# A fused two-layer attention, FFN and expert kernel: paired 32-row max products, keys by DMA transposes, results kept in PSUM, new orders

**Trace summary.** The page is one execution under the profiler, slowest core; times in us unless marked ns, Lnnn a source line. Parts: engine busy times, 40 slices in busy tenths (PEclk is TensorE's granted clock), DMA queues, the critical chain, the costliest instruction groups (busy, mean ns, idle before and its releaser), DMA issues.

```text
span 1232.5 us, 27848 instructions
## 1 busy us (share of the span) xinstructions
PE 1122.8 (91%) x10033; PEld 805.9 (65%) x10033; DVE 1043.8 (85%) x2728; ACT 836.8 (68%) x1685; POOL 695.4 (56%) x827
## 2 busy tenths in 40 slices
PE   4498889999999898998899999999989999999998
PEld 3476656666767575665767567576757666767676
DVE  6778897998989899899798989999998988878553
ACT  2144567777877686777678667777867777867655
POOL 3222235557564747567374746748474747476775
PEclk9699999999999999999899999999999999999999
DMA  6222205022312111121302112221211122020100
GB/s 197 53 48 48 63 5 87 4 48 59 73 28 52 30 32 43 44 51 39 59 13 58 31 38 44 54 61 29 54 34 30 24 52 43 1 52 4 40 10 9
DMA packets 151400, 53.67 MB, mean 44 GB/s; under 512 B 116833, under 2 KB 150625, under 8 KB 150881
## 3 DMA queue, kind: packets, MB, share of 16 engines
q1 hardware_dynamic: 149248, 47.82, 18.5%
q10 hardware_dynamic: 2016, 4.08, 0.9%
HBM read 24.73 MB, written 4.19 MB: 23 GB/s over the span
## 4 chain that ended last, share of the span: by engine, by line
PE 57%; DVE 28%; ACT 6%; issue 3%; SPq 2%; POOL 2%; DMA 1%; POOLq 0%; DVEq 0%; ACTq 0%
PE py L783 11%; PE pg L773 3%; PE pa L597 3%; DVE moe L1363 3%; DVE q_st L1202 3%; PE pg L775 3%; PE pg L774 3%; PE pu L773 3%; PE pu L775 3%; PE pu L774 3%; PE pa L633 3%; DVE xn L1251 2%; PE pb L680 2%; ACT probs L849 2%; DVE h L1272 2%
## 5 line engine op out<-in xcount | busy, mean ns | idle before, releaser
L1000 POOL TENSOR_TENSOR moe<-moe 128x512 f32<-128x512 f32 x256 | 329.9, 1292 | 299.4 <-ACT moe L931 179.2
L783 PEld LDWEIGHTS py<-wd_s,moe 128*128 128x128 f32 x1856 | 236.4, 192 | 26.5 <-issue 3.9
L783 PE MATMUL py<-wd_s,moe 128*128 128x128 f32 x1856 | 250.1, 278 | 3.0 <-ACT side L927 1.7
L915 ACT ACTIVATE tg<-pg 128x512 f32<-128x512 f32 x232 | 139.9, 603 | 86.3 <-PE pg L775 84.1
L1202 DVE TENSOR_REDUCE q_st<-pa 128x4 f16<-128x480 f32 x256 | 168.0, 656 | 24.8 <-PE pa L597 23.0
L1363 DVE SCALAR_TENSOR_TENSOR moe<-tg,pg 128x512 f32<-128x512 f32 x232 | 157.5, 679 | 30.4 <-ACT tg L915 28.0
L849 ACT ACTIVATE probs<-pa 120x512 f32<-120x512 f32 x256 | 139.3, 602 | 26.2 <-PE pa L623 25.9
L931 ACT ACTIVATE moe<-pu 128x512 f32<-128x512 f32 x232 | 140.1, 604 | 19.7 <-PE pu L775 16.7
L597 PE MATMUL pa<-kbd,qht 128*128 128x480 f16 x256 | 95.5, 373 | 17.4 <-DVE q_st L1202 13.9
L773 PE MATMUL pg<-x4h,wg_h 128*128 128x512 f16 x232 | 89.3, 385 | 14.2 <-DVE moe L1363 12.7
L955 POOL TENSOR_SCALAR xn<-x,lnm,lnr 128x128 f32<-128x128 f32 x192 | 97.2, 518 | 2.6 <-POOL lnr L950 0.7
(11 more groups left out here) (198 smaller groups left out, 2663.9 us busy)
## 6 DMA issues: line engine op xcount, KB each, us to landing
kbd<-kht SPq DMA_DIRECT2D x512, 3.8 KB
xin<-in_x SPq DMA_DIRECT2D x16, 256.0 KB, 3.1
xres<-in_x SPq DMA_DIRECT2D x16, 256.0 KB, 3.0
out_x<-acc SPq DMA_DIRECT2D x16, 256.0 KB, 2.6
ctxt_a<-in_ctx_t SPq DMA_DIRECT2D x16, 240.0 KB, 3.2
ctxt_b<-in_ctx_t SPq DMA_DIRECT2D x16, 240.0 KB, 3.3
ctxn_b<-in_ctx SPq DMA_DIRECT2D x16, 240.0 KB, 4.1
wd_s<-in_wd ACTq DMA_DIRECT2D x1, 1024.0 KB, 8.8
```

Source lines behind the costliest of these rows:

```text
L783: mm = pe.matmul(moe_y(g, e)[:, j, :], hu[:, u % 3, j * S:(j + 1) * S], wd_s[:, u, :], start=(half == 0 and j == 0), stop=(half == 1), ski ...
L915: act.activation(tg[:, u % 2, 0:wide], moe_bank("g", g, u)[:, 0:wide], ACT.Tanh, scale=0.5 / WSCALE)\
L1000: pool.tensor_tensor(hu[:, u % 3, 0:wide], gw[:, u % 3, 0:wide], us[:, u % 3, 0:wide], ALU.mult)\
```

**Timings so far.**

| what | value |
|---|---|
| time, median of 3 | 1234.42 us (1233.16 to 1234.88) |
| profiled execution | 1234.41 us, span 1232.5 us |
| TensorE products busy | 1122.8 us (91%) |
| VectorE busy | 1043.8 us (85%) |
| ScalarE busy | 836.8 us (68%) |
| GpSimd busy | 695.4 us (56%) |
| chain that ended last | PE 57%, DVE 28%, ACT 6%, issue 3% |
| DMA issues of keys into the block-diagonal tile | 512 of 3.8 KB |

**Computes.**

```python
    x = x + _L0_xattn_ref(_layernorm(x, axis=-1), ctx_1024, ...)  # 16 heads of 8; q and k are RMS-normalised
    x = x + _L0_ffn_ref(_layernorm(x, axis=-1), ...)              # rounded to 8 bits, 128->512, conv of 3, silu, rounded, 512->128
    x = x + _L1_xattn_ref(_layernorm(x, axis=-1), ctx_1024, ...)  # one head of 128
    x = x + _L1_ffn_ref(_layernorm(x, axis=-1), ...)              # 8 experts of 256
    return x
```

```python
        scores = jnp.einsum('bhsd,bhtd->bhst', q, k) * scale
        attn = jax.nn.softmax(scores, axis=-1)
...
            scale = 127.0 / jnp.clip(jnp.max(jnp.abs(x), axis=-1, keepdims=True), 1e-05)
            return jnp.clip(jnp.round(x * scale), -128, 127) / scale
...
        output = jnp.einsum('bqk,bkd->bqd', attn, knowledge_feature)
        fused = jnp.concatenate([bert_feature, output], axis=-1)
        return jnp.einsum('bqf,of->bqo', fused, w2_w) + w2_b
```

**Patch.** The keys are no longer copied into a block-diagonal tile of 128 rows with 16 DMAs for each half group. ScalarE writes each sequence's keys into a padded tile (kx), and one DMA transpose a sequence makes the new kbd from it, in which each 32-row part holds four heads. A max product then has 32 rows; two of them go to two banks, and one maximum reads both banks. The rounding of the FFN's input moves from VectorE to ScalarE (add the rounding constant) and GpSimd (take it off, scale). tanh and the exponentials of the second attention are written back into the bank that they came from. The context is multiplied with the second half of w2 ahead of the attention (cw), in place of the product of probabilities and context (oc), and the natural context is no longer loaded. The scales inv2 are made in one instruction for four. All orders and the places of unread products (166 before, 183 after) are new.

```diff
-LINKS_N, LINKS_B, LINKS_D = 13, 10, 7
-S0, S1, BM, BO, PB = range(5)
+LINKS_N, LINKS_B, LINKS_D = 13, 8, 7
+S1, S0, BM, BO, PB = range(5)
...
+        kx = sb("kx", [128, GB, HQ, 136], F16)
         v_st2 = sb("v_st2", [128, 2, GB, H, HD + 1])
-        qht2, kht = sb("qht2", [128, 2, GB, S], F16), sb("kht", [128, GB, 128], F16)
-        kbd = sb("kbd", [128, GB, H, SC], F16)
+        qht2 = sb("qht2", [128, 2, GB, S], F16)
+        kbd = sb("kbd", [128, GB, HQ, 128], F16)
...
-                elif name == "kbd0":
-                    sp.wait_ge(kht_in.sem, kht_in.at(g, 16))
-                    if g == 0:
-                        sp.wait_ge(kbd_clear.sem, 1)
-                    elif first_half(g) > first_half(g - 1):
-                        sp.wait_ge(max_ps.sem, max_ps.at(g - 1, 4 * size(g - 1)))
-                    else:
-                        sp.wait_ge(max_ps.sem, max_ps.at(g - 1, 4 * first_half(g)))
-                    load_part(g, 0)
-
-            def load_part(g, half):
-                part = slice(0, first_half(g)) if half == 0 else slice(first_half(g), size(g))
-                for h in range(H):
-                    rows = slice(h * HD, (h + 1) * HD)
-                    sp.dma_start(kbd[rows, part, h, :], kht[rows, part, 0:SC]).then_inc(kbd_in[half][h // HQ].sem, 16)
 
             def do_m(name, t, c, g):
-                sp.wait_ge(kht_in.sem, kht_in.at(g, 16))
-                if g == 0:
-                    sp.wait_ge(kbd_clear.sem, 1)
+                sp.wait_ge(kx_done.sem, kx_done.at(g, t + 1))
                 if later(g):
-                    sp.wait_ge(max_ps.sem, max_ps.at(g - 1, 4 * size(g - 1)))
-                load_part(g, 1)
+                    sp.wait_ge(max_ps.sem, max_ps.at(g - 1, 2 * min(t + 1, size(g - 1))))
+                sp.dma_start_transpose(kbd[:, t, :, :], kx[:, t, :, :].rearrange("p i x -> p (i x)")[:, 0:HQ * 128])\
+                    .then_inc(kbd_in[t].sem, 16)
...
-                half, begins = int(t >= first_half(g)), t in (0, first_half(g))
-                if begins:
-                    pe.wait_ge(kbd_in[half][c].sem, kbd_in[half][c].at(g, 16 * HQ))
-                    if t == 0 and c == 0:
+                if c == 0:
+                    pe.wait_ge(kbd_in[t].sem, arrivals(t, g))
+                    if t == 0:
                         pe.wait_ge(qht_in.sem, qht_in.at(g, 16))
-                take(BM, max_done, g, 4 * t + c + 1)
-                pe.matmul(pa[:, BM, 0:4 * SC], qht2[:, g % 2, t, :],
-                          kbd[:, t, 4 * c:4 * c + 4, :], start=True, stop=True).then_inc(max_ps.sem, 1)
+                take(S0, max_done, g, 2 * t + c + 1)
+                take(BM, max_done, g, 2 * t + c + 1)
+                for psum, part in ((S0, 2 * c), (BM, 2 * c + 1)):
+                    r = slice(32 * part, 32 * part + 32)
+                    mm = pe.matmul(pa[:, psum, 0:4 * SC], qht2[r, g % 2, t, :], kbd[r, t, :, 0:SC], start=True, stop=True)
+                mm.then_inc(max_ps.sem, 1)
 
             def do_a(name, t, c, g):
...
-                    take(PB, cv_done, g, t + 1)
+                    take(PB, h2_done, g, t + 1)
...
-            d_read = {"xn3t": xn3t_done, "bf": bf_done, "s1": p1_done, "p1t": p1t_done, "oc": oc_done,
+            d_read = {"xn3t": xn3t_done, "bf": bf_done, "s1": p1n_done, "p1t": p1t_done, "cw": cw_done,
...
-                elif step == "oc":
+                elif step == "cw":
                     for j in seqs:
-                        mm = pe.matmul(pd[:, j * S:(j + 1) * S], ctxn_b[0:SC, j, :], p1t[0:SC, j * S:(j + 1) * S],
-                                       start=True, stop=True)
-                    mm.then_inc(oc_ps.sem, 1)
+                        mm = pe.matmul(pd[0:SC, j * D:(j + 1) * D], ctxt_b[:, j, :], aw2_s[:, 1, :], start=True, stop=True)
+                    mm.then_inc(cw_ps.sem, 1)
                 elif step == "fused":
                     for j in seqs:
                         pe.matmul(pd[:, j * D:(j + 1) * D], xn3t[:, j * S:(j + 1) * S], aw2_s[:, 0, :],
                                   start=True, stop=False)
-                        mm = pe.matmul(pd[:, j * D:(j + 1) * D], oct_[:, j * S:(j + 1) * S], aw2_s[:, 1, :],
+                        mm = pe.matmul(pd[:, j * D:(j + 1) * D], p1t[0:SC, j * S:(j + 1) * S], ctxw[0:SC, j, :],
                                        start=False, stop=True)
                     mm.then_inc(fu_ps.sem, 1)
...
+                elif name == "kx":
+                    act.wait_ge(kf_done.sem, kf_done.at(g))
                     if later(g):
-                        act.wait_ge(kht_in.sem, kht_in.at(g - 1, 16))
-                    act.activation(k_hi[0:SC, 0:n, :], kb[0:SC, 0:n, :], ACT.Copy).then_inc(kh_done.sem, 1)
+                        for j in range(size(g - 1)):
+                            act.wait_ge(kbd_in[j].sem, arrivals(j, g - 1))
+                    else:
+                        act.wait_ge(kx_clear.sem, 1)
+                    for j in range(n):
+                        act.activation(kx[0:SC, j, :, 0:128].rearrange("p i (c x) -> p c i x", c=HQ)[:, :, :, 0:HD],
+                                       kb[0:SC, j, :].rearrange("p (c i d) -> p c i d", c=HQ, i=HQ), ACT.Copy)\
+                            .then_inc(kx_done.sem, 1)
...
+                if name == "round":
+                    act.wait_ge(sc1_done.sem, sc1_done.at(g))
+                    for j in range(n):
+                        ins = act.activation(xn2[:, j, :], xn2[:, j, :], ACT.Identity, bias=magic[:, 0:1], scale=sc1[:, j:j + 1])
+                    ins.then_inc(xr_done.sem, 1)
...
-                    act.activation(th[:, t % 2, 0:wide], cv[:, t % 2, 0:n, :], ACT.Tanh, scale=0.5).then_inc(th_done.sem, 1)
+                    act.activation(pb[:, 0:wide].rearrange("p (t s) -> p t s", t=n), cv[:, t % 2, 0:n, :], ACT.Tanh, scale=0.5).then_inc(th_done.sem, 1)
...
-                        ins = act.activation(p1[:, j, :], pd[:, j * SC:(j + 1) * SC], ACT.Exp, bias=nmax1[:, j:j + 1],
+                        ins = act.activation(pd[:, j * SC:(j + 1) * SC], pd[:, j * SC:(j + 1) * SC], ACT.Exp, bias=nmax1[:, j:j + 1],
                                              scale=D ** -0.5, accum_out=l1[:, j:j + 1])
...
+                elif name == "xq":
+                    pool.wait_ge(xr_done.sem, xr_done.at(g))
+                    for j in range(n):
+                        ins = pool.tensor_scalar(xn2[:, j, :], xn2[:, j, :], unmagic[:, 0:1], am1[:, j:j + 1], ALU.add, ALU.mult)
+                    ins.then_inc(xq_done.sem, 1)
...
-                dve.wait_ge(max_ps.sem, max_ps.at(g, 4 * t + c + 1))
-                dve.tensor_reduce(q_st2[:, g % 2, t, 4 * c:4 * c + 4, 3 * HD],
-                                  pa[:, BM, 0:4 * SC].rearrange("p (h k) -> p h k", h=4), AX.X, ALU.max,
+                dve.wait_ge(max_ps.sem, max_ps.at(g, 2 * t + c + 1))
+                dve.tensor_reduce(q_st2[:, g % 2, t, 8 * c:8 * c + 8, 3 * HD].rearrange("p (b h) -> p b h", b=2),
+                                  pa[:, S0:BM + 1, 0:4 * SC].rearrange("p b (h k) -> p b h k", h=4), AX.X, ALU.max,
                                   negate=True).then_inc(max_done.sem, 1)
 
...
-                    elif t == 2:
-                        cb.mark(dve.reciprocal(sc1[:, 0:n], am1[:, 0:n]))
-                    elif t == 3:
-                        for j in range(n):
-                            ins = dve.tensor_scalar(xn2[:, j, :], xn2[:, j, :], sc1[:, j:j + 1], MAGIC, ALU.mult, ALU.add)
-                        cb.mark(ins)
                     else:
-                        for j in range(n):
-                            ins = dve.tensor_scalar(xn2[:, j, :], xn2[:, j, :], MAGIC, am1[:, j:j + 1],
-                                                    ALU.subtract, ALU.mult)
-                        ins.then_inc(xq_done.sem, 1)
+                        dve.reciprocal(sc1[:, 0:n], am1[:, 0:n]).then_inc(sc1_done.sem, 1)
                 elif name == "xit":
...
-                    dve.scalar_tensor_tensor(out=h2[:, t, 0:wide], in0=th[:, t % 2, 0:wide], scalar=1.0,
+                    dve.scalar_tensor_tensor(out=h2[:, t, 0:wide], in0=pb[:, 0:wide], scalar=1.0,
...
-                    ins = dve.tensor_scalar(inv2[:, t:t + 1], am2[:, t:t + 1], wm2[:, 0:1], None, ALU.mult)
                     if t == n - 1:
-                        cb.mark(ins)
+                        cb.mark(dve.tensor_scalar(inv2[:, 0:n], am2[:, 0:n], wm2[:, 0:1], None, ALU.mult))
...
-                    dve.tensor_tensor(p1[:, 0:n, :], p1[:, 0:n, :], rl1[:, 0:n].unsqueeze(2).broadcast_to([128, n, SC]),
+                    dve.tensor_tensor(p1[:, 0:n, :], pd[:, 0:n * SC].rearrange("p (t k) -> p t k", t=n), rl1[:, 0:n].unsqueeze(2).broadcast_to([128, n, SC]),
```

More of the change, by code:

```diff
@@ L71 @@
+        "mmbbcbnbdbbbbdcbbbbcadcc",
     ),
     "pe": (
[L73 to L76, removed]
@@ new lines @@
```

(99 more changed lines are left out.)

97 lines of the change are left out of this document (25 added, 72 removed).

**Estimate beforehand.** TensorE was taken to bound the kernel where the change acts, VectorE close behind. From 1234 us, 26 us of products and 8 us of waits were taken off, with a few us more of unread products: 1202 us, range 1180 to 1226.

**Effect.** Run time went down by 2.6%.

The changed kernel takes 1203.35 us, the kernel before 1234.56 us on the same chip: a ratio of 0.9744, with a 95% interval of 0.9725 to 0.9763, so about 31 us less. The forecast was 1202 us. One of the four executions of the changed kernel took 1824.9 us at a mean granted clock of 0.56 and is left out; the other three lie within 3 us.

The account below looks back on a forecast made before the run.

Parts of the forecast that it names:

- The sum: Whole kernel: 1234 - 26 - 8 us, with a few us more of unread products, giving 1202 us.
- products that leave TensorE: Max products on TensorE: 256 of 480 columns become 128 pairs on separate row groups, saving some 26 us.
- TensorE's waits for VectorE: TensorE's waits for the rounding (15.7 us) and the maxima (13.9 us), taken as 8 us less.
- what leaves TensorE counts almost in full: Long middle stretches: TensorE is busy 268 of 290 and 281 of 300 us, so its saved work shortens the time.
- VectorE's relief sized at 8 us: VectorE loses near 95 us of work, which counts only where TensorE waited for it: 8 us.
- shrink by half at most: TensorE's waits for rounding and maxima halve, no more: rounding crosses three engines, each pair of maxima holds two banks.
- TensorE bounds the kernel: Where the change acts, TensorE is the limit, at clock 0.98 to 1.00, with VectorE close behind at 261 to 276 us.
- neighbouring products on separate rows overlap: Score products on TensorE: 1024 of 216 ns each keep it busy only 50.7 us, so neighbours overlap.
- The way to the other side: Strongest slower case: held banks make TensorE wait more than it saves, 1245 us; chance of slower by over 0.2%: 0.09.
- the shared bank: PSUM bank that the paired maximum keeps and that scores and keys also need, so that TensorE waits.
- the FFN's single bank: The FFN's only bank, which tanh keeps until its product is read, so that TensorE waits.

**Why the prediction came out right in time and wrong in its sum.**

**The time.** Forecast 1202 us in a range of 1180 to 1226, measured 1203.35 (ratio 0.9744, interval 0.9725 to 0.9763). The size was right, and the direction, but partly by luck. The sum had 26 us for products that leave TensorE and 8 us for TensorE's waits for VectorE; in the kernel before, the first measured 5 to 7 us and the second 25, so the two errors nearly cancelled.

**The main cause is VectorE's relief, above all the rounding of the FFN's input that left it.** In the kernel before, leaving that rounding out and shortening the maxima (68.6 us less on VectorE), with all orders and products as they were, took 25 us off the time: 1206.31 us. All of TensorE's waits for VectorE but the one at the start fell from 56.4 to 32.8 us there, and the wait for the rounding, 15.7 of the 56.4, went away; with the whole change they add up to 15.7. In the changed kernel, the rounding put back on VectorE alone cost 27 us: 1227.87 us. The overlap of the paired products is the smaller part when it is taken out of the kernel before, but the changed kernel can't do without it: there its loss costs 25 us (1227.94 us).

**Wrong: "what leaves TensorE counts almost in full", sized 26 us.** The stream time, the time in which a product's columns pass through TensorE, was sized well: putting both products of a pair on the same rows, so that they can't overlap, added 24.6 us to TensorE's busy time. But in the kernel before, half of the columns taken out of each product removed 21.6 us of busy time and only 4.7 us of the time (1228.15 us), and 6.5 us where VectorE had been relieved first. The step that failed was to read a busy share of 94% and a clock of 0.98 to 1.00 as a bound. The page had the contrary beside it: 28% of the chain on VectorE, and waits of TensorE for VectorE at several lines. The change itself hardly moved TensorE's busy time (1122.8 to 1121.7 us), although the max products' own busy time fell from 95.5 to 48.8 us and the unread products' rose by only 8.1. The busy time of the page is a union of instructions that overlap, and why it did not follow is not shown.

**Wrong: VectorE's relief sized at 8 us.** That VectorE would lose some 95 us was right (95.9 measured). But TensorE's waits for the rounding and for the maxima, 15.7 and 13.9 us, were to shrink by half at most, and the sum took 8 us, which is less than half of them (14.8) and has no reason given. They fell to 0.9 and 3.2 us, by 25.5 us together, although the rounding crosses three engines and a pair of maxima holds two banks. Other waits were not counted at all: the one for VectorE's gated product, 12.7 us before, fell to 2.3. Work on an engine that runs a fixed list also delays the steps behind it. With the rounding back in the changed kernel, the waits for the gated product, for the maxima and for the query stacks rose from 8.6 to 31.8 us, though none of them is a wait for the rounding.

**Right, with a condition: TensorE bounds the kernel.** After the change it comes near to that. Its pairs without overlap then cost 25 us, the full 24.6 us of busy time, and 71% of the chain is on it, in place of 57%; but VectorE's work counts there too, as the rounding's 27 us show. That neighbouring products on separate rows overlap was read from the score products, which overlap in the trace; products on all 128 rows do so as well (1856 of 278 ns in 250.1 us), so that row did not show what separate rows are worth. Putting both products of a pair on the same rows does. The Trainium skill, page "TensorEngine Tiling (Array Packing)", section Tiling Modes, states that different tiles can load weights and multiply in parallel; the traces agree, 48.8 us for the 256 products in pairs on two row groups against 74.4 us on one. The same page's section Performance Considerations warns that tiling speeds up TensorE but not the emptying of PSUM; in the changed kernel this did not set in, as TensorE's wait for the maxima fell from 13.9 to 3.2 us.

**The orders.** The forecast gave them no gain of their own, which no run contradicts: the kernel before, with its old orders, half of the columns in each max product, shorter maxima and no rounding, takes 1198.88 us, a ratio of 0.9741, no more than the change with its new ones (0.9744). That run leaves the rounding out, while the change does it on ScalarE and GpSimd, so it does not measure what the orders are worth. With both products of a pair on the same rows, the rounding on VectorE and two maxima for one, the changed kernel takes 1250.87 us, 18 us more than the kernel before. So its new orders, or the parts of the change not tried alone, suit the new load and not the old.

**The way to the other side did not come.** It was that the shared bank and the FFN's single bank make TensorE wait. Those waits are small in the trace of the changed kernel: for the maxima 3.2 us of the max products, 1.4 us of the scores and 1.1 us of the keys, and 0.3 us of FFN products for the product with tanh. What the FFN's bank costs by itself was not tried.

**Misjudged besides.** GpSimd was to take on about 33 us and ScalarE 50; their busy times rose by 0.9 and 32.4 us. The rounding did bring GpSimd 28.0 us, but its other work became shorter, among it the normalisations of 128x128 (518 to 463 ns in the mean). What this was worth was not tried.

**What to carry to other kernels.**

Before a busy share is taken as the bound, add up the waits of that engine for each other one, and look at which engines the chain passes through; then remove the work in question from the old kernel alone, even at the price of its output, and see whether the time follows. Where engines run fixed lists, work moved off the second-busiest engine can be worth as much as work taken off the busiest, or more: in the kernel before, 69 us off VectorE gave 25 us, and 22 us off TensorE gave 5. A cost found by putting work back into the new kernel isn't what its removal gave in the old: for the same stream time of TensorE, putting it back cost 25 us and taking it out gave 5 to 7.

**What the runs showed of the hardware.**

- Two products of 32 rows and 480 columns into two banks take the time of one: 48.8 us for 128 pairs on two row groups, 74.4 us on the same one, at 370 to 377 ns each.
- One maximum over two banks (960 elements, 1158 ns) saves 154 ns against two of 480 that each follow a wait (656 ns each), and 66 ns against two issued one behind the other, which overlap (1224 ns for a pair). The Trainium skill, page "VectorE: DVE Perf Modes", section "The TRN2 errata", gives VectorE 120 cycles beside those for the elements when the source is in PSUM, at 0.96 GHz. By that figure one instruction less saves about 125 ns, an estimate; the trace's 154 ns for two that do not overlap is near it.
- VectorE's rounding was held up where GpSimd worked at the same time. These are the rounding's two groups and the product with tanh in the kernel before, with least, median and longest ns:

```profile
L1247 DVE TENSOR_SCALAR xn<-xn,sc x64: 260/281/1425, 110.9 to 1107.8; 128x128 f32<-128x128 f32 x64
```

```profile
L1251 DVE TENSOR_SCALAR xn<-xn,am x64: 271/285/1328, 112.3 to 1108.7; 128x128 f32<-128x128 f32 x64
```

```profile
L1272 DVE SCALAR_TENSOR_TENSOR h<-th,cv x64: 662/692/1743, 120.6 to 1132.7; 128x512 f32<-128x512 f32 x64
```

And this is one place of the kernel before on the timeline (start and length in us), VectorE first and then GpSimd:

```profile
560.64 2.69 DVE L1251 TENSOR_SCALAR xn<-xn,am 128x128 f32<-128x128 f32 x4
```

```profile
560.82 1.21 POOL L975 TENSOR_SCALAR q_st<-q_hi 128x1024 f16<-128x1024 f16 x1 [2.65 <-DVE q_hi L1186]
562.00 1.26 POOL L1000 TENSOR_TENSOR moe<-moe 128x512 f32<-128x512 f32 x1
```

Four instructions whose median is 285 ns take 2.69 us there and end as the second of GpSimd's instructions does (563.33 against 563.26). So the mean of 570 ns stands for short instructions and a few with long waits inside them, and the mean of 875 ns of the product with tanh looks alike. With tanh in PSUM its longest is 692 ns, the mean 680. The Trainium skill, page "SBUF — State Buffer", section "SBUF: two separate sides", states that VectorE, with two SBUF inputs or in a two-port mode, and GpSimd take a shared pair of ports by turns for a whole instruction; this stretch of the trace agrees. How much of the 27 us that the rounding costs, put back on VectorE in the changed kernel, comes from this was not run apart. Its first group has a mean of 543 and a median of 283 ns there, so some 17 of the 45.9 us of rounding are such waits by an estimate (64 times 260 ns).
